# A two-layer graph network on one Trainium2 core: the reciprocal roots of the two layer norms between the edge passes are computed as a power on GpSimd

## The edit

ScalarE's roots and VectorE's reciprocals of the update's two norms go. GpSimd does both instead: it adds eps to the variances of a chunk (128x20), waits for that to be written, and raises the sum to the power -0.5, with a constant column of -0.5 as the second operand, into the scale. It does this at the start of the ticks at which ScalarE took the roots. VectorE's shift then waits for GpSimd. The root and reciprocal of the prologue stay.

```diff
-            alpha, bg = carve(1), carve(1)
+            alpha, bg, root = carve(1), carve(1), carve(1)
...
+            s_root, s_even = sem("u_root"), sems("u_even", 2)
...
+                    def powers(k, c):
+                        pool.wait_ge(s_var[k], c + 1)
+                        v = var[k][:, tiles(c)]
+                        pt(v, v, eps.broadcast_to([P, n]), ALU.add).then_inc(s_even[k], 1)
+                        pool.wait_ge(s_even[k], c + 1)
+                        pt(scale[k][:, tiles(c)], v, root.broadcast_to([P, n]), ALU.pow).then_inc(s_std[k], 1)
+
...
+                    pool.memset(root, -0.5).then_inc(s_root, 1)
+                    pool.wait_ge(s_root, 1)
                     pool.wait_ge(s_wg, 6 * 16)
                     for tick in ticks():
+                        c = tick // CQ
+                        if tick % CQ == 0 and c and c - 1 < CH:
+                            powers(0, c - 1)
+                        if tick % CQ == 3 and 0 <= c - 2 < CH:
+                            powers(1, c - 2)
                         if live(tick - TO_NORM):
                             affine(tick - TO_NORM)
...
-                    def roots(k, c):
-                        act.wait_ge(s_var[k], c + 1)
-                        nc.scalar.activation(var[k][:, tiles(c)], var[k][:, tiles(c)], ACT.Sqrt, bias=eps).then_inc(s_std[k], 1)
-
...
                     for tick in ticks():
                         c = tick // CQ
-                        if tick % CQ == 0 and c and c - 1 < CH:
-                            roots(0, c - 1)
-                        if tick % CQ == 3 and 0 <= c - 2 < CH:
-                            roots(1, c - 2)
                         if tick % CQ == 4 and c + 1 < CH:
                             exponentials(c + 1)
...
                     def affine(k, c):
                         ts = tiles(c)
                         dve.wait_ge(s_std[k], c + 1)
-                        link(v.reciprocal(scale[k][:, ts], var[k][:, ts]))
                         v.scalar_tensor_tensor(shift[k][:, ts], both[k][:, ts], -0.5, scale[k][:, ts], ALU.mult, ALU.mult).then_inc(s_aff[k], 1)
```

## The computation

```python
def _layernorm(x, axis=-1, eps=1e-05):
    m = jnp.mean(x, axis=axis, keepdims=True)
    v = jnp.var(x, axis=axis, keepdims=True)
    return (x - m) / jnp.sqrt(v + eps)

# x (12500, 128), 212500 edges sorted by dst, edge_attr (212500, 128), 4 heads of 32
h = jnp.maximum(_layernorm(x), 0.0)
x = x + L0(h)      # attention over the edges -> agg, and then, for each node:
...
    skip = feat @ Ws + bs
    g = jax.nn.sigmoid(jnp.concatenate([skip, agg, skip - agg], axis=-1) @ Wg + bg)
    rst = g * skip + (1.0 - g) * agg
    mu = rst.mean(-1, keepdims=True)
    var = rst.var(-1, keepdims=True)
    rst = (rst - mu) * jax.lax.rsqrt(var + 1e-05) * gamma + beta     # norm 0
    rst = jnp.where(rst >= 0, rst, alpha * rst)
...
h = jnp.maximum(_layernorm(x), 0.0)                                   # norm 1
x = x + L1(h, edge_attr)   # a second attention over the edges; starts with h @ W_src.T, h @ W_dst.T
```

## Baseline

| | |
|---|---|
| time, median of 3 runs | 4735.41 us (4730.89 to 4736.43) |
| the profiled execution: its own time, its span | 4739.03 us, 4737.2 us |
| busy share of the span: PE, PEld, DVE, ACT, POOL | 71%, 64%, 67%, 41%, 69% |
| mean granted TensorE clock | 0.855 of full speed |
| DMA, mean over the span | 144 GB/s |

### One profiled run, no edit

How to read it: one execution, slowest core, us unless ns; L and a number is a source line. 1 busy time by engine, 2 the same in 40 slices (tenths; PEclk the granted TensorE clock), 3 DMA queues, 4 the chain that set the end, 5 groups by cost and what they waited for, 6 DMA issues and landing times. The chain is left out here.

```text
span 4737.2 us, 99087 instructions
## 1 busy us (share of the span) xinstructions
PE 3363.0 (71%) x23829; PEld 3041.1 (64%) x24188; DVE 3163.5 (67%) x9159; ACT 1964.7 (41%) x4219; POOL 3273.5 (69%) x3467
## 2 busy tenths in 40 slices
PE   5566666666666666666656888888888888888886
PEld 3455555556565555655655777777777777777775
DVE  6356666666666666666582777777777777777776
ACT  3233333333333333333464444444444444444443
POOL 1377777777777777777254777777777777777771
PEclk8778888888878888788676899999999999999997
DMA  7756555655656555555526555555555555555554
GB/s 217 222 166 170 166 168 167 168 168 166 169 168 168 168 167 168 167 168 168 130 60 126 121 118 118 120 119 119 116 120 119 120 118 121 120 120 118 120 117 123
DMA packets 907660, 681.13 MB, mean 144 GB/s; under 512 B 436509, under 2 KB 751250, under 8 KB 907283
## 3 DMA queue, kind: packets, MB, share of 16 engines
q1 hardware_dynamic: 774475, 349.61, 28.8%
q0 software_dynamic: 133120, 330.78, 27.1%
HBM read 628.06 MB, written 51.80 MB: 144 GB/s over the span
## 5 line engine op out<-in xcount | busy, mean ns | idle before, releaser
L627 POOL DMA_INDIRECT ARENA<-hs_table,ARENA x1664 | 1585.7, 953 | 518.8 <-issue 487.3
L627 POOL DMA_INDIRECT ARENA<-qv_table,ARENA x1664 | 1576.4, 947 | 515.2 <-issue 486.3
L711 PE MATMUL banks<-ARENA 128*128 128x128 f32 x9984 | 1524.2, 310 | 501.9 <-ACT SUM L773 389.9
L711 PEld LDWEIGHTS banks<-ARENA 128*128 128x128 f32 x9984 | 1382.4, 219 | 582.8 <-issue 581.5
L871 DVE TENSOR_TENSOR ARENA<-ARENA,banks 128x512 f32<-128x512 f32 (+1 forms) x832 | 785.0, 944 | 3.1 <-issue 1.0
L744 ACT ACTIVATE ARENA<-banks 128x512 f32<-128x512 f32 (+1 forms) x832 | 494.4, 594 | 647.4 <-PE banks L648 261.6
L840 DVE TENSOR_TENSOR ARENA<-ARENA,banks 128x512 f32<-128x512 f32 x416 | 285.8, 687 | 712.0 <-DMA ARENA<-qv_table,ARENA 618.3
L773 ACT ACTIVATE SUM<-banks,b_v 128x512 f32 x416 | 286.3, 688 | 1032.4 <-DVE ARENA L884 1026.2
L664 PE MATMUL banks<-ARENA 128*128 128x132 f32 x3328 | 644.0, 327 | 0.0
L657 PEld LDWEIGHTS banks<-ARENA 128*128 128x128 f32 x3328 | 571.8, 244 | 57.2 <-issue 23.3
L657 PE MATMUL banks<-ARENA 128*128 128x128 f32 x3328 | 566.5, 327 | 31.8 <-DVE ARENA L840 10.6
(11 more groups left out here) (182 smaller groups left out, 3280.9 us busy)
## 6 DMA issues: line engine op xcount, KB each, us to landing
ARENA<-ks_table SPq DMA_DIRECT2D x1664, 64.0 KB
ARENA<-in_xe_T SPq DMA_DIRECT2D x416, 256.0 KB
ARENA<-qv_table,ARENA POOLq DMA_INDIRECT x1664
ARENA<-flag_table SPq DMA_DIRECT2D x416, 64.0 KB
ARENA<-hs_table,ARENA POOLq DMA_INDIRECT x1664
ARENA<-ed_table SPq DMA_DIRECT2D x1664, 3.0 KB
qv_table<-ARENA SPq DMA_DIRECT2D x50, 256.0 KB, 4.2
ks_table<-ARENA SPq DMA_DIRECT2D x25, 512.0 KB, 4.3
```

The costliest lines, as they stand in the source:

```text
L627: pool.indirect_dma_start(out=ring[k][:, j * width:j * width + row], out_offset=None, in_=table, in_offset=bass.IndirectOffsetOnAxis(ap=in ...
L711: last = nc.tensor.matmul(at, tile(msg[r % 2], j * S + s), tile(onehot[r % 2], j), start=j == 0, stop=j == GT - 1, skip_group_check=True)
```

## Forecast, written ahead of the run

The update was taken as a ring of engines in fixed orders, VectorE busiest, edge passes untouched. Stalls 11 us, reciprocals 2.6 us and table loads 2 us made some 15 us of gain with the power hidden: 4721 us, between 4712 and 4752.

## Measured

Run time stayed within half a per cent, up by 0.34%.

The changed kernel takes 4751.74 us (median of 6 runs, 4750.35 to 4754.45) against 4735.92 us (median of 6, 4730.89 to 4737.57): ratio 1.0034, 95% interval 1.0024 to 1.0043, 15.8 us slower. The profiled execution took 4752.71 us with a span of 4750.9 us; the mean granted clock of TensorE is 0.848 of full speed.

What follows compares the result with a forecast made beforehand.

Steps and rivals of the forecast that it cites:

- The price of the power: GpSimd's power in the update: no row priced it; up to about 1.4 us hidden, each further microsecond paid up to ten times.
- Its row of a subtraction: GpSimd's subtraction of 128x80 takes 0.39 us, so 0.3 us was an upper estimate for its add of 128x20.
- The cover: After the variances VectorE runs the gated sum and its statistics, about 1.9 us, before it needs the scale.
- The stalls behind the roots: VectorE's waits for ScalarE's scaled rows: seven in ticks with a root, 1.3 to 2 us each, counted as 11 us won.
- The reciprocals: Ten reciprocals of 0.26 us leave VectorE in the update: 2.6 us won.
- The table loads: ScalarE's loads of 1.283 us, four at the roots plus those bringing the exponential back, go: counted as 2 us.
- its rival: Power worked out number by number, 10 us each: VectorE held some 85 us less 15, about 4805 us; slower had 0.25.

## Looking back

### Why the prediction was wrong

The prediction said 15 us faster (4721 us); the kernel became 15.8 us slower. Its range reached 4752 us and so held the measured 4751.74 us by a hair, which was luck: the reasoning behind the forecast pointed the other way.

**The cause.** GpSimd's power of 128x20 takes 3.55 us, and VectorE, which works in a fixed order, waits for it at the shift: 19.9 us over the update. With the power turned into a multiplication (0.23 us) at the same place the kernel took 4731.25 us, 20.5 us less than the changed kernel's 4751.74 us and 4.9 us less than the kernel before it. So the length of this one operation makes all of the loss, and the move of the work to GpSimd without that length makes no net loss.

**The price of the power was left to a guess.** This is the step that failed first. The prediction found no row with a price, forecast the time as if the power were hidden, which by its own reckoning needs one of up to about 1.4 us, and said that each further microsecond is paid up to ten times. At the measured 3.55 us this reckoning gives 10 x (3.55 - 1.4) = 21.5 us of loss against 15 us of gain, 6.5 us slower: the right sign, but less than half of the 15.8 us. The rest is in the steps below. Its row of a subtraction (0.39 us for 128x80) says nothing about a power.

**The cover (what VectorE does while the power runs) was counted ten times and exists seven times.** The prediction let VectorE run the gated sum and its statistics, 1.9 us, while the power is worked out, in every tick with a root. The last three roots come after the last gated group: there VectorE waited 4.53, 3.95 and 3.94 us with nothing to do, where the kernel before waited 0.38 us at each. These three make 12.4 of the 19.9 us of waiting. In the covered seven the cover was too short for norm 1 (2.1 us of waiting at each of its three) and nearly long enough for norm 0 (0.20, 0, 0 and 0.83 us), where VectorE also computes gates and still waits 1.35 us for ScalarE before the gated sum. With only those three as powers the kernel took 4747.42 us, 11.3 us over the kernel before; with those three put back on ScalarE and the other seven as powers it took 4744.81 us, 8.7 us over it. Tick by tick in the traces the three cost 10.1 us and the seven 6.6 us. In the kernel with the multiplication the first 25 ticks, with their seven places, end 4.7 us ahead of the kernel before, and in the changed kernel 6.1 us behind it: there the length of the seven powers turns a gain into a loss, a difference of 10.8 us.

**The stalls behind the roots were counted seven times and go three times.** The prediction took 11 us for seven ticks in which VectorE would no longer wait for ScalarE. The seven waits are that long in the kernel before (10.9 us by its timeline), but the four of norm 0, 5.4 us of it, did not go. VectorE's wait for ScalarE's rows fell by 4.6 us only, from 22.9 to 18.3 us, over the whole update. The ticks that won are the three of norm 1's roots (13, 18 and 23), by 1.55, 2.05 and 2.05 us. In the four of norm 0 the rows to be scaled also need the gates of the next chunk, and VectorE computes those right behind the variances, so that ScalarE is held at the same place by something else. The changed kernel's waits of ScalarE show it (L1232 is its scaling of the rows, L1284 the last gate operation; total us, times, longest us):

```profile
ACT SUM L1232 <- DVE ARENA L1284: 14.6, 4, 5.8
```

and its timeline at the first power (L189 is the last variance operation):

```profile
2332.68 0.18 DVE L189 SCALAR_TENSOR_TENSOR ARENA<-ARENA 128x20 f32<-128x20 f32 x1
...
2333.30 0.18 DVE L1284 TENSOR_TENSOR ARENA<-ARENA 128x20 f32<-128x20 f32 x1
...
2333.57 2.17 ACT L1232 ACTIVATE SUM<-banks,ARENA 128x128 f32<-128x128 f32 x8 [3.61 <-DVE ARENA L1284]
```

The kernel before has the same wait of ScalarE for 0.7 us only, because its root stood in it. Taking away one of two waits that end 0.6 us apart won next to nothing: in these four ticks VectorE still waits 1.35 us for the rows in both kernels (1.37 us in one of them before).

**The reciprocals were worth less than their busy time.** Their 2.7 us went, but the shift behind them grew from 3.6 to 8.9 us. At eight of the ten places the end of the power lets GpSimd's next multiplication (128x512) and VectorE's shift start at nearly the same moment, and the two collide: the shift takes 1.06 us. At the other two, where no multiplication follows at once, it takes 0.18 us. In the kernel before it took 0.36 us on average. The Trainium skill, SBUF — State Buffer, section "Who interferes with whom", says that a VectorE instruction with two inputs in SBUF and a GpSimd instruction that reads SBUF exclude each other, and that the one which started first keeps the port; the trace agrees for this pair: the multiplication runs from 2477.57 to 2478.66 us, and the shift, started at 2477.64, ends at 2478.70. It doesn't agree for the power, which reads SBUF too: VectorE's gated sum, with two inputs in SBUF, ran inside powers at its usual length (the rows stand at the end of this text), and here the measurement decides. With GpSimd's power turned into a multiplication of 128x20 the shifts take 5.8 us, so part of this comes with the move to GpSimd as such.

**The table loads**, 1.283 us each in the kernel before, are gone from the update; no run priced them alone. The Trainium skill, ScalarE: Activation LUTs, section "What ACT_TABLE_LOAD costs", gives about 1283 ns for one, and the trace agrees. All that the removal brings, loads included and net of what the move to GpSimd costs, is the 4.9 us of the run with the multiplication, with an interval of about 2 to 10 us, against 15 us forecast. So the forecast gain was too large by a factor of about three, and the loss, which the prediction kept for its rival, was the larger side.

What stays open: VectorE's waits at the seven covered powers are 7.5 us of the 10.8 us that their length costs. How much of the rest is the collision of the shift, and how much is later waits and collisions that moved, was not taken apart by a run.

### What to carry to other kernels

Before a small operation is moved to an engine that takes its place in a fixed order of waits, get its price on that engine for that operation, not for an addition of its size; here one operation took fifteen times the other. Count the cover at each place where the wait stands, the drain of the pipeline included: there the work that hides a latency has run out, and three of ten places made 60% of the loss. And a stall is only won if the work behind it has no second condition that comes true at nearly the same time.

### What the runs showed of the hardware

A power on GpSimd took 3.55 us for 128x20 (3.53 to 3.64 us in the timelines, at all ten places), where an addition or a multiplication took 0.23 us. While the power ran, VectorE was hardly slowed. In the four ticks of norm 0 with a power (5, 10, 15 and 20) all four instructions of the gated sum, which read two operands from SBUF, ran wholly inside it and took 1.14 us together, as in the kernel before; at tick 5:

```profile
2333.33 3.58 POOL L1140 TENSOR_TENSOR ARENA<-ARENA 128x20 f32<-128x20 f32 x1
2334.82 1.14 DVE L1290 SCALAR_TENSOR_TENSOR ARENA<-ARENA,SUM 128x128 f32<-128x128 f32 x4 [1.35 <-ACT SUM L1232]
```

At ticks 13, 18 and 23, where the power started while they ran, they took 1.26, 1.13 and 1.13 us. Beside GpSimd's operations of 128x512 the same four are slowed. The timeline of the changed kernel at tick 24:

```profile
2465.56 1.10 POOL L1126 TENSOR_TENSOR ARENA<-ARENA 128x512 f32<-128x512 f32 x1
2465.57 2.93 DVE L1290 SCALAR_TENSOR_TENSOR ARENA<-ARENA,SUM 128x128 f32<-128x128 f32 x4
...
2466.74 1.09 POOL L1128 TENSOR_TENSOR ARENA<-ARENA 128x512 f32<-128x512 f32 x1
```

They took 2.93 us in place of 1.13 us. So the length of an instruction on GpSimd doesn't by itself hold up VectorE: 1.1 us at 128x512 did, 3.5 us of power at 128x20 did not. Whether the amount of data or the kind of operation makes the difference was not measured apart.
